# Cross-attention in a decoder layer: values as the stationary operand, totals transposed in place of outputs

**Profile.** How to read it: one execution, slowest core, us unless ns; L and a number is a source line. 1 busy time by engine, 2 the same in 40 slices (tenths; PEclk the granted TensorE clock), 3 DMA queues, 4 the chain that set the end, 5 groups by cost and what they waited for, 6 DMA issues and landing times. The chain is left out here.

```text
span 3582.5 us, 74532 instructions
## 1 busy us (share of the span) xinstructions
PE 3082.4 (86%) x21952; PEld 2769.4 (77%) x21952; DVE 2115.6 (59%) x7148; ACT 2156.8 (60%) x5692; POOL 1034.4 (29%) x1098
## 2 busy tenths in 40 slices
PE   6889989888889989888889998998888999986960
PEld 5778888777778888887778888887777888885950
DVE  4655556665565556655665656666656555664546
ACT  5656666665565666655666666666655666664633
POOL 2232223333232223333332222333332222320027
PEclk9999999999999999999999999999999999997985
DMA  5111122111111122211111111211111111113326
GB/s 196 55 47 50 52 55 58 51 51 46 54 48 47 51 55 57 55 41 50 52 49 52 46 53 53 56 44 50 49 52 47 53 42 52 52 40 127 141 79 220
DMA packets 109018, 226.63 MB, mean 63 GB/s; under 512 B 17223, under 2 KB 25810, under 8 KB 106400
## 3 DMA queue, kind: packets, MB, share of 16 engines
q1 hardware_dynamic: 102688, 212.59, 20.4%
q0 software_dynamic: 6144, 12.37, 1.1%
HBM read 108.20 MB, written 33.55 MB: 40 GB/s over the span
## 5 line engine op out<-in xcount | busy, mean ns | idle before, releaser
L928 DVE CUSTOM_DVE_ANT_0 masked<-score,mask_add 128x334 f32<-128x334 f32 x1024 | 511.2, 504 | 665.2 <-PE score L510 619.9
L534 PE MATMUL out_ps<-v_s,prob_t 128*128 128x64 f32 (+1 forms) x6144 | 822.9, 272 | 26.5 <-DVE o_s L915 23.4
L534 PEld LDWEIGHTS out_ps<-v_s,prob_t 128*128 128x128 f32 (+1 forms) x6144 | 786.9, 196 | 41.7 <-DVE o_s L915 41.7
L690 ACT ACTIVATE prob<-masked,low 128x334 f32<-128x334 f32 x1024 | 587.3, 574 | 369.2 <-DVE low L928 356.7
L510 PE MATMUL score<-k_d,q_d 128*128 128x334 f32 x2048 | 555.8, 358 | 106.0 <-DVE q_d L819 69.4
L977 POOL TENSOR_SCALAR mask_add<-mask_in 128x1024 bf16<-128x1024 uint8 x256 | 267.7, 1046 | 1082.1 <-DVE low L928 1036.8
L698 ACT ACTIVATE prob_t<-prt 128x384 f32<-128x384 f32 x1024 | 491.9, 480 | 110.8 <-PE out_ps L534 97.8
L522 PE MATMUL prt<-consts,prob 128*128 128x128 f32 x3072 | 519.4, 279 | 28.3 <-ACT prob_t L698 28.2
L522 PEld LDWEIGHTS prt<-consts,prob 128*128 128x128 f32 x3072 | 387.6, 143 | 58.4 <-ACT prob_t L698 44.5
L510 PEld LDWEIGHTS score<-k_d,q_d 128*128 128x128 f32 x2048 | 317.9, 195 | 136.9 <-issue 91.4
L651 ACT ACTIVATE v_s<-prt 128x512 f32<-128x512 f32 (+1 forms) x192 | 114.5, 596 | 322.6 <-PE prt L408 322.6
(11 more groups left out here) (182 smaller groups left out, 6514.6 us busy)
## 6 DMA issues: line engine op xcount, KB each, us to landing
k_d<-k_d SPq DMA_DIRECT2D x512, 167.0 KB, 2.7
mask_in<-in_mask SPq DMA_DIRECT2D x128, 256.0 KB, 2.9
f_t_in<-in_f_t SPq DMA_DIRECT2D x32, 333.0 KB, 3.7
x_t_in<-in_x_t SPq DMA_DIRECT2D x32, 256.0 KB, 3.4
x_in<-in_x SPq DMA_DIRECT2D x32, 256.0 KB, 2.6
x_dram<-x SPq DMA_DIRECT2D x32, 256.0 KB, 2.0
wi_in<-in_wi SPq DMA_DIRECT2D x8, 1024.0 KB, 6.1
wo_in<-in_wo_e SPq DMA_DIRECT2D x8, 1024.0 KB, 8.2
```

The costliest lines, as they stand in the source:

```text
L534: mm = pe.matmul(out_ps[:, c * DK:c * DK + DK], prob_t[0:rows, n % 2, k * P:k * P + P], v_s[0:rows, k, h * DK:h * DK + DK], start=(k == 0) ...
L690: act.activation(prob[:, s % 4, 0:NKP], masked[:, s % 2, :], ACT.Exp, bias=low[:, s:s + 1], scale=-1.0, accum_out=total[:, s:s + 1]).then_ ...
L928: dve.tensor_tensor_reduce(masked[:, s % 2, :], score[s % 2][:, 0:NKP], mask_add[:, s % (4 * RING), :], -SCALE, 3e38, ALU.add, ALU.min, lo ...
```

**Starting point.**

| | before |
|---|---|
| runs, us | 3574.73, 3597.49, 3602.47 |
| profiled execution, first to last instruction, us | 3582.5 |
| busy TensorE / its weight loads / VectorE / ScalarE / GpSimd | 86% / 77% / 59% / 60% / 29% |
| one head pair, from 1700.07 to 1708.09: its length | 8.02 us |
| busy in it: TensorE, weight loads, VectorE, ScalarE, GpSimd | 8.02, 7.92, 5.18, 6.74, 1.04 us |
| granted TensorE clock in it | 1.00 |
| the longest waits of TensorE's scores: for VectorE's `q_d` / for VectorE's `low` | 69.4 us / 18.7 us in the whole span |

**Computes.**

```python
q = (queries @ Wq.T + bq).reshape(b, 256, 16, 64).transpose(0, 2, 1, 3)
att = einsum('bhqd,bhdk->bhqk', q, k_new) * scale          # 256 x 333 a head
att = concatenate([where(mask, -inf, att[..., :256]), att[..., 256:]], -1)
att = softmax(att, axis=-1)
out = einsum('bhqk,bhkd->bhqd', att, v_new)                # 256 x 64 a head
out = out.transpose(0, 2, 1, 3).reshape(b, 256, 1024) @ Wo.T + bo
```

**Patch.** For each head pair, the values of a head become the stationary operand (64 columns) and the transposed probabilities of all 256 queries stream past them; the two heads write to the two halves of PSUM's partitions, so the outputs come out with channels on partitions. The totals of a pair, one column each, are copied to 64 columns each by GpSimd and transposed by TensorE. VectorE takes the reciprocal of the transposed totals, 128 partitions by 256 elements, and multiplies the outputs by it. The transposes of the outputs go, and the split reads SBUF. The value matmuls of a pair stand in one step, the steps of the pipeline's end are 13, and some buffers now share memory. Lists of semaphores and buffers are cut here.

```diff
@@ -188,8 +186,8 @@
         mask_add = sb("mask_add", [P, 4 * RING, NKP], BF16)
 
         e_x = sb("e_x", [P, 4, C])
-        lin_q = sb("lin_q", [P, KC, S])
-        lin_k = sb("lin_k", [P, TT, C])
+        lin_q = e_x[:, 0:KC, :]
+        lin_k = e_x[:, KC:KC + TT, :]
@@ -212,14 +210,15 @@
         low = sb("low", [P, STEPS])
         prob = sb("prob", [P, 4, PW])
         total = sb("total", [P, STEPS])
-        inv_total = sb("inv_total", [P, 4])
-        prob_t = sb("prob_t", [P, 2, PW])
-        o_s = sb("o_s", [P, 2, TT, P])
+        total_cols = lin_kv[:, :, 0:P].rearrange("p t (i d) -> p t i d", d=DK)
+        inv_rows = sb("inv_rows", [P, S])
+        prob_t = sb("prob_t", [P, 2, 2, 3, S])
+        o_n = lin_at
         o_t = split("o_t", [P, 2, S])
         x2 = sb("x2", [P, TT, C])
 
...
@@ -490,11 +492,34 @@
...
+            def heads_output(b, j):
+
+                if j == 0:
+                    pe.wait_ge(values_ready, 6 * b + 6)
+                wait(pe, o_ready, PAIRS * b + j)
+                pe.wait_ge(prob_t_ready, STEPS * b + 4 * j + 4)
+                for k in range(3):
+                    rows = KT_TILES[k]
+                    for i in range(2):
+                        h = 2 * j + i
+                        mm = pe.matmul(out_ps[half(i), 0:S], v_s[0:rows, k, h * DK:h * DK + DK],
+                                       prob_t[0:rows, j % 2, i, k, :], start=(k == 0), stop=(k == 2),
+                                       skip_group_check=True)
+                mm.then_inc(heads_full, 1)
+
+            def totals_on_rows(b, j):
+
+                pe.wait_ge(totals_ready, PAIRS * b + j + 1)
+                for t in range(TT):
+                    mm = pe.transpose(out_ps[:, S + t * P:S + t * P + P],
+                                      total_cols[:, t, :, :].rearrange("p i d -> p (i d)"), ident)
+                mm.then_inc(out_full, 1)
+
             def attend(b):
 
 
 
-                for s in range(STEPS + 11):
+                for s in range(STEPS + 13):
                     j = s // 4
                     if s < STEPS:
                         h, t = s // TT, s % TT
...
                         for k in range(3):
                             mm = pe.transpose(prt[n % 2][:, k * P:k * P + P], prob[:, n % 4, k * P:k * P + P], ident)
                         mm.then_inc(prt_full, 1)
-                    n = s - 5
-                    if 0 <= n < STEPS:
-                        h, c = n // TT, n % 4
-                        if n == 0:
-                            pe.wait_ge(values_ready, 6 * b + 6)
-                        if c == 0:
-                            wait(pe, o_ready, PAIRS * b + n // 4)
-                        pe.wait_ge(prob_t_ready, STEPS * b + n + 1)
-                        for k in range(3):
-                            rows = KT_TILES[k]
-                            mm = pe.matmul(out_ps[:, c * DK:c * DK + DK], prob_t[0:rows, n % 2, k * P:k * P + P],
-                                           v_s[0:rows, k, h * DK:h * DK + DK], start=(k == 0), stop=(k == 2))
-                        mm.then_inc(out_full, 1)
-                    j, r = divmod(s - 11, 4)
+                    j, r = divmod(s - 8, 4)
                     if 0 <= j < PAIRS and r == 0:
-                        ps, full = fill(b, f"o_t{j}")
-                        pe.wait_ge(o_ready, PAIRS * b + j + 1)
-                        for t in range(TT):
-                            mm = pe.transpose(ps[:, t * P:t * P + P], o_s[:, j % 2, t, :], ident)
-                        mm.then_inc(full, 1)
+                        heads_output(b, j)
+                    j, r = divmod(s - 9, 4)
+                    if 0 <= j < PAIRS and r == 0:
+                        totals_on_rows(b, j)
                     if s % 4 == 3 and s // 4 + 2 < PAIRS:
                         keys(b, s // 4 + 2)
-                    j, r = divmod(s - 13, 4)
+                    j, r = divmod(s - 14, 4)
                     if 0 <= j < PAIRS - 1 and r == 0:
                         output(b, j)
 
@@ -682,7 +693,7 @@
                 act.activation(flat(x1_t[0]), ps[:, :], ACT.Copy).then_inc(rounded, 1)
                 values(b, 5)
                 queries(b, 0)
-                for s in range(STEPS + 11):
+                for s in range(STEPS + 13):
                     j = s // 4
                     if s < STEPS:
                         wait(act, prt_full, STEPS * b + s - 3)
...
+                        jn, i, t = n // 4, n // 2 % 2, n % 2
+                        if n % 4 == 0:
+                            wait(act, heads_full, PAIRS * b + jn - 1)
                         act.wait_ge(prt_full, STEPS * b + n + 1)
-                        act.activation(prob_t[:, n % 2, :], prt[n % 2][:, 0:PW], ACT.Copy).then_inc(prob_t_ready, 1)
+                        act.activation(prob_t[:, jn % 2, i, :, t * P:t * P + P],
+                                       prt[n % 2][:, 0:PW].rearrange("p (k q) -> p k q", k=3),
+                                       ACT.Copy).then_inc(prob_t_ready, 1)
                     j, r = divmod(s - 11, 4)
                     if 0 <= j < PAIRS and r == 0:
-                        ps, _ = own(f"o_t{j}", b)
-                        act.activation(o_t[0][:, j % 2, :], ps[:, 0:S], ACT.Copy).then_inc(rounded, 1)
+                        act.wait_ge(o_ready, PAIRS * b + j + 1)
+                        act.activation(o_t[0][:, j % 2, :], o_n[:, j % 2, :], ACT.Copy).then_inc(o_rounded, 1)
...
-                for s in range(STEPS + 11):
-                    j, r = divmod(s - 9, 4)
+                for s in range(STEPS + 13):
+                    j, r = divmod(s - 10, 4)
                     if 0 <= j < PAIRS and r == 0:
-                        dve.wait_ge(out_full, STEPS * b + 4 * j + 4)
-                        link(dve.reciprocal(inv_total[:, :], total[:, 4 * j:4 * j + 4]))
-                        if j >= 2:
-                            k, n = gen_at(b, f"o_t{j - 2}")
-                            dve.wait_ge(gen_full[k], n)
-
-                        for i in range(2):
-                            last = dve.tensor_tensor(
-                                o_s[:, j % 2, :, i * DK:i * DK + DK],
-                                out_ps[:, i * P:i * P + P].rearrange("p (t d) -> p t d", t=TT),
-                                inv_total[:, 2 * i:2 * i + 2].unsqueeze(2).to_broadcast([P, TT, DK]), ALU.mult)
-                        last.then_inc(o_ready, 1)
+                        dve.wait_ge(out_full, PAIRS * b + j + 1)
+                        dve.reciprocal(inv_rows[:, :], out_ps[:, S:2 * S]).then_inc(inv_ready, 1)
+                        dve.wait_ge(inv_ready, PAIRS * b + j + 1)
+                        dve.tensor_tensor(o_n[:, j % 2, :], out_ps[:, 0:S], inv_rows[:, :], ALU.mult
+                                          ).then_inc(o_ready, 1)
                     j = s // 4
                     if s < STEPS:
                         wait(dve, prob_ready, STEPS * b + s - 1)
@@ -937,7 +945,9 @@
                         queries(b, j + 1)
                     j, r = divmod(s - 12, 4)
                     if 0 <= j < PAIRS and r == 0:
-                        rest(b, f"o_t{j}", o_t[0][:, j % 2, :], o_t[1][:, j % 2, :], S)
+                        dve.wait_ge(o_rounded, PAIRS * b + j + 1)
+                        dve.tensor_tensor(o_t[1][:, j % 2, :], o_n[:, j % 2, :], plain(o_t[0][:, j % 2, :]),
+                                          ALU.subtract).then_inc(o_split, 1)
                 assert done[0] == CHAIN, done
 
             dve.memset(k_d[:, :, :, NK:NKP].bitcast(F32), 0.0).then_inc(dve_zeros, 1)
@@ -977,6 +987,15 @@
                 pool.tensor_scalar(mask_add[:, slot:slot + 4, 0:S], mask_in[:, u % 2, part:part + 4, :], MASKED, 1.0,
                                    ALU.mult, ALU.mult).then_inc(mask_ready, 1)
 
+            def totals(b, j):
+
+                pool.wait_ge(prob_ready, STEPS * b + 4 * j + 4)
+                wait(pool, out_full, PAIRS * b + j)
+                stand(pool, pool_stood)
+                pool.tensor_copy(total_cols[:, :, :, :],
+                                 total[:, 4 * j:4 * j + 4].rearrange("p (i t) -> p t i", i=2).unsqueeze(3)
+                                 .to_broadcast([P, TT, 2, DK])).then_inc(totals_ready, 1)
+
             def values(b, n):
 
                 t, cols = n // 2, slice(n % 2 * 512, n % 2 * 512 + 512)
@@ -1056,10 +1075,13 @@
                 last.then_inc(x1_bias_ready, 1)
                 for j in range(2, PAIRS):
                     mask(b, j)
+                    totals(b, j - 2)
                     if j == 2 and router:
                         router_scatter(b - 1)
                     if j == 4 and not last_batch:
                         split_x(b + 1)
+                totals(b, PAIRS - 2)
+                totals(b, PAIRS - 1)
                 if not last_batch:
                     split_f(b + 1)
 
```

(25 more changed lines are left out.)

**Outcome.** The edit cost 7.7% of the run time.

| | before | after |
|---|---|---|
| median, us | 3597.68 | 3920.05 |
| lowest to highest, us | 3574.73 to 3602.47 | 3863.29 to 3966.42 |
| ratio after to before, 95% interval | | 1.0771 (1.0679 to 1.0863) |
| profiled execution, first to last instruction, us | 3582.5 | 3963.8 |

The change makes the kernel slower by 7.7%. The four executions after took 3863, 3874, 3966 and 3966 us; the upper two ran at a mean granted clock of 0.90, the lower two at 0.927 and 0.921, the ratio is taken over the lower two (3868.9 us in the mean), and the profiled one is of the upper two (0.902), so that its half-clock stretches are longer than in the executions that the ratio compares. By the ratio the change costs 277 us, by the medians 322 us.

The account below looks back on a forecast made before the run. A ring through VectorE's long reciprocal and TensorE's value matmuls was to bound a pair at about 8.5 us instead of 8.02: +3 us a batch, second pair -1, tail +1 to 2, +100 us over 32 batches; 3700 us, likely 3540 to 3930.

Parts of the forecast that it names:

- The side: Whole kernel: slower by over 1%, chance 0.65; within 1% 0.13, faster by over 1% 0.22.
- the ring of waits: Attention, per head pair: masked, keys, reciprocal, product, masked, queries, then TensorE's score and value matmuls; closes at about 8.5 us.
- the price of the reciprocal: VectorE, 256 elements a partition instead of 4: 6.5 ns an element, thus about 1.8 us.
- the column halves side by side: TensorE's twelve value passes of 256 columns: about 1.4 us if the halves overlap, which no row shows.
- TensorE off the critical path: TensorE's sum per pair falls from 8.02 to about 7.2 us with halves side by side; the ring takes about 8.5.
- The case that did not come, passes one after the other: Twelve value passes take 2.5 us on TensorE, the ring closes at 9.6 us; about +400 us in all.
- over 32 batches that is +100 us: Sum over batches with halves side by side: full-ring pairs, second pair and tail together cost +100 us.
- forecast 3: Six of a batch's eight pairs run in the full ring: +3 us a batch.
- forecast 1 to 2: Tail of a batch, with the long reciprocal behind the last values: loses 1 to 2 us.
- forecast 1: Second pair of a batch, now without value matmuls: gives back about 1 us.
- the forecast's way to the other side: Reciprocal costs like other 256-wide operations, ring opens, TensorE gains some 0.6 us a pair: about 3450 us; over 1% faster, 0.22.

**Why the prediction was right on the side and wrong on the size.**

The forecast was slower, 3700 us, with 3540 to 3930 us as its range; it took 3920.05 us. The side and the ring of waits behind it were right. The median is just inside the range, with two of the four executions above it, but the cost was forecast at about 100 us and came out at 322 us by the medians, 277 us by the ratio.

**The main cause is VectorE's reciprocal over 128 x 256 elements.** It takes 1757 ns. With a copy of the same shape in its place (424 ns), and the reciprocal taken of the 128 x 4 totals instead, the otherwise unchanged kernel took 3654.71 us instead of 3920.05 us, 1.4% above the kernel before and not 7.7%. With the value matmuls one step later in both, the same exchange took the kernel from 3864.28 to 3488.80 us. Added alone to the kernel before, where nothing waits for its result, the same reciprocal cost 1.4%, so its price depends on the order around it. In the changed kernel it stands in VectorE's order between the keys of a pair and its queries, and the next pair's first score waits for those queries: 286.6 us over the span, 69.4 us before.

Right, point by point: the price of the reciprocal, worked out from rows of 4 and 16 elements (about 1.8 us, measured 1.757); the column halves side by side (about 1.4 us for twelve passes, measured 1.45); the ring of VectorE's masked passes, keys, reciprocal and queries and TensorE's value matmuls and scores (8.5 us, measured 8.80 at full clock; the terms as written add up to only 8.1 to 8.3 us, so 8.5 was nearer than its working); TensorE off the critical path (busy 7.43 of those 8.80 us). The case that did not come, passes one after the other, was put at +400 us, where its own terms give about +320 us.

**The step that failed is the sum: a ring at a fixed speed, "over 32 batches that is +100 us".** Two terms were wrong in it.

The first is missing: TensorE's clock. Behind TensorE's waits its granted clock falls in stretches to 0.50, which is 1.2 GHz; one fall came at 1630.2 us, after TensorE had waited 1.32 us for VectorE and 0.64 us for ScalarE. Ahead of the experts, the stage behind the batches, these stretches are 154 us in the profile before and 618 us in the profile after, whose mean clock is 0.902. At the mean clocks of 0.921 and 0.927, at which the changed kernel took 3868.9 us, they are an estimated 400 to 450 us (twice the lost share of the span, less the 160 us at half clock in the experts). In the profile after they do not lie in the steady pairs, the fifth to the seventh, where TensorE waits 1.0 to 1.5 us a pair at full clock, but in the second to the fourth pair (306 us, 129 before), in the last pair (106 us, none before) and on the way to the next batch (205 us, 24 before). What runs in them takes longer: twelve value passes 2.28 us at a mean clock of 0.62 instead of 1.45 us, a fourth pair 10.29 us where the fifth took 8.80 us. With matmuls of zeros put where TensorE waited, and nothing changed on the other engines, the half-clock stretches shrank to 123 us and the kernel took 3781.16 us (ratio to before 1.0526 instead of 1.0771). Against the 3868.9 us that the ratio is taken from, the clock is worth 88 us, or about 2.4 points of the 7.7, net of what the zeros themselves cost.

The second is mis-sized: the ring and the tail at full clock. The kernel with the zeros is still 5.3% above the kernel before. Its profiled execution is 191 us longer, 6.0 us a batch where the forecast's terms had 3 to 4; what the zeros themselves cost is in this. The third to the seventh of a batch's eight pairs take 4.8 us more (forecast 3), for the ring closed at 8.8 and not 8.5 us and the last interval, 7.49 us before, rose to it too; the way from a batch's last score to the next batch's first takes 2.3 us more (forecast 1 to 2); the second pair gives back 0.6 us (forecast 1) and the last pair 0.5 us.

The forecast also knew one ring only, and there were more. With the reciprocal kept and only the value matmuls moved behind the second score, the pair fell from 8.79 to 8.32 us and the kernel stayed at 3864.28 us: in another ring, VectorE's keys wait for ScalarE's keys, and these stand behind the masked pass and the queries that follow the reciprocal. With the reciprocal replaced by the copy and the value matmuls where the change has them, a ring through the DMA copy of the keys held the pair at 8.34 us. Only with both put right was the operand swap's gain to be seen: the third to the seventh pair in 7.6 us in the mean instead of 8.0, the shortest in 6.99 us on a TensorE that is always busy, and 3488.80 us, 3.0% under the kernel before. So the forecast's way to the other side, about 3450 us with a cheap reciprocal, was nearly right for the gain but not for what it takes: the cheap reciprocal alone gave 3654.71 us.

What stays open: which part of the 2.3 us between batches is the reciprocal's length, which is other waiting, and which is the cost of the zeros; and why the clock falls in the early pairs and not in the steady ones.

**What to carry to other kernels.**

Before an operand's layout is turned, look at what the turn does to the small vector operations on the other engines: here a reciprocal went from 4 to 256 elements a partition, and taking it ahead of the transposition instead, with the matmuls moved behind the next score, turned +7.7% into -3.0%. In a pipeline with several engines in fixed order, sum each ring of waits, not each engine's busy time, and expect a second ring just below the first when one is opened. When a change moves the limit away from TensorE, price its clock as well: here the steady pairs kept theirs, but part of the work of the early pairs and of the way between batches ran at half the clock, and filling the waits gave 88 us back.

**What the runs showed of the hardware.**

- VectorE's reciprocal costs by the element: 176 ns for 128 x 4, 254 ns for 128 x 16, 1757 ns for 128 x 256, where a copy of 128 x 256 from PSUM took 424 ns. That is about 6.3 ns an element ((1757 - 176) / 252).
- Two matmul streams to the two halves of PSUM's partitions overlap, in f32 as well: twelve passes of 256 columns in 1.45 us at full clock, the two of a couple starting 7 ns apart.
- The granted clock was at 0.50 for 618 us ahead of the experts in the profiled execution of the changed kernel (mean 0.902), and for 123 us (mean 0.962) with TensorE's waits filled and the other engines' work unchanged. A steady pair ran at 1.00 in both, with TensorE busy 7.43 of 8.80 us and 8.51 of 8.87 us.
